# Feeding the FFN's input through transposing DMA loads instead of TensorE transposes

## The edit

The normalisation's output goes to DRAM as tokens by features, straight from xn2b, which now has two buffers. The TensorE transposes of it (tensor_x2T) and VectorE's copies (vector_x2f) are gone. Each FFN group's input is loaded by eight transposing transfers of 512 tokens by 128 features each, with one semaphore per group buffer in place of four. The transposes of k (tensor_kT), which use the same PSUM bank, now wait for the older reader of that bank. Positions of the loads in SyncE's program stay.

```diff
-    xn2b = sb("xn2b", [128, D], BF16)
-    xn2f = [sb(f"xn2f{i}", [128, D], BF16) for i in range(2)]
+    xn2b = [sb(f"xn2b{i}", [128, D], BF16) for i in range(2)]
...
     def attn_stores(e, c):
...
-        e.wait_ge(s_x2f, c + 1)
+        e.wait_ge(s_x2, c + 1)
         e.dma_start(out=xn2_d[L * c:L * (c + 1), :],
-                    in_=xn2f[c % 2][:, :]).then_inc(d_n[c % 2], 16)
+                    in_=xn2b[c % 2][:, :]).then_inc(d_n[c % 2], 16)
...
     def fx_load(e, g):
-        for j in range(4):
-            c = 4 * g + j
-            e.dma_start(out=fxn2[g % 2][:, :].rearrange("q (s t) -> q s t", s=KSL)
-                        [:, :, 128 * j:128 * (j + 1)],
-                        in_=xn2_d[L * c:L * (c + 1), :].rearrange(
-                            "q (s t) -> q s t", s=KSL)).then_inc(d_fx[g % 2][j], 16)
+        for k in range(KSL):
+            e.dma_start_transpose(out=fxn2[g % 2][:, 512 * k:512 * (k + 1)],
+                                  in_=xn2_d[512 * g:512 * (g + 1), 128 * k:128 * (k + 1)]
+                                  ).then_inc(d_fx[g % 2], 16)
...
     def tensor_kT(e, c):
-        if c:
-            e.wait_ge(s_x2f, c)
-        elif XT[c]:
+        if XT[c]:
             e.wait_ge(s_xnf, XT[c][0] + 1)
+        elif c:
+            e.wait_ge(s_S, c)
...
-    def tensor_x2T(e, c):
-        e.wait_ge(s_x2, c + 1)
...
-        for k in range(KSL):
-            ins = e.transpose(tbb[:, 128 * k:128 * (k + 1)], xn2b[:, 128 * k:128 * (k + 1)],
-                              idn[:, :])
-        ins.then_inc(s_tx2, 1)
...
     def tensor_slot(e, s):
         tensor_P(e, s, 1)
-        if s:
-            tensor_x2T(e, s - 1)
         fill(5)
...
-    def vector_x2f(e, c):
-        e.wait_ge(s_tx2, c + 1)
-        if c >= 2:
-            e.wait_ge(d_n[c % 2], 16 * (c // 2))
-        e.tensor_copy(out=xn2f[c % 2][:, :], in_=tbb[:, :]).then_inc(s_x2f, 1)
...
     def vector_fx(e, g):
-        for j in range(4):
-            e.wait_ge(d_fx[g % 2][j], 16 * (g // 2 + 1))
+        e.wait_ge(d_fx[g % 2], 16 * KSL * (g // 2 + 1))
...
     def scalar_x2(e, c):
-        if c:
-            e.wait_ge(s_tx2, c)
-        e.activation(out=xn2b[:, :].rearrange("q (j k r) -> q k j r", j=8, k=8),
+        if c >= 2:
+            e.wait_ge(d_n[c % 2], 16 * (c // 2))
+        e.activation(out=xn2b[c % 2][:, :].rearrange("q (j k r) -> q k j r", j=8, k=8),
```

More of the change, by code:

```diff
@@ L266, in build @@
                                                sem("s_b3"), sem("s_v3"), sem("s_p3"))
-    s_x2, s_tx2, s_x2f = sem("s_x2"), sem("s_tx2"), sem("s_x2f")
+    s_x2 = sem("s_x2")
     d_dqi = [sem(f"d_dqi{i}") for i in range(3)]
@@ L277, in build @@
     d_b2 = sem("d_b2")
-    d_fx = [[sem(f"d_fx{i}{j}") for j in range(4)] for i in range(2)]
+    d_fx = [sem(f"d_fx{i}") for i in range(2)]
     d_mi = [sem(f"d_mi{j}") for j in range(3)]
@@ L432, in sync_ffn @@
             e.wait_ge(d_n[b], 16 * 8)
-        e.wait_ge(s_tx2, NCH)
         for c in range(3):
@@ L694, in tensor_ffn @@
                     e.wait_ge(s_y, 2 * NCH)
-                if N == NF + 10:
-                    tensor_x2T(e, NCH - 1)
                 if N >= NF + 3:
@@ L751, in vector_prog @@
             vector_dequant2(e, m)
-        vector_x2f(e, NCH - 1)
         for m in range(4, 32 - NQ2E):
@@ L924, in vector_slot @@
         fill(3)
-        if s:
-            vector_x2f(e, s - 1)
         vector_pe(e, s, 1)
```

## The program it belongs to

```python
# layer 0, first half: a gated linear recurrence over the tokens, between two normalisations
h  = _layernorm(x)
xn = _layernorm(h) * ln_g + ln_b
w, k, v, r = sigmoid(xn @ Wx @ Ww + bw), xn @ Wk, xn @ Wv, sigmoid(xn @ Wr)   # 16 heads of 64
state = (1 - w)[..., None] * state + k[..., None] * v[..., None, :]           # per token
y  = einsum('bhd,bhde->bhe', r, state) @ Wo
u  = x + _layernorm(y)
# second half: an FFN with int weights (128 rows per scale) between two normalisations
n2 = _layernorm(_layernorm(u)) * ln_gamma + ln_beta
z  = silu(n2 @ dequant(fc1_q) + fc1_bias) @ dequant(fc2_q) + fc2_bias         # 1024 -> 4096 -> 1024
out = u + _layernorm(_layernorm(u) + 0.5 * z)
```

## The kernel as it stood

| what | before |
|---|---|
| median of 3 runs | 952.94 us (952.63 to 953.74) |
| the profiled execution's own time | 953.08 us |
| span of its slowest core (8 cores: 943.8 to 951.5) | 951.5 us |
| TensorE matmul busy (PE) | 883.5 us, 93% |
| VectorE busy (DVE) | 445.1 us, 47% |
| ScalarE busy (ACT) | 367.1 us, 39% |
| GpSimd busy (POOL) | 266.9 us, 28% |
| DMA | 137.61 MB, mean 145 GB/s |

### Profiler output for the unedited kernel

One profiled execution on the slowest core, in us unless ns is written; L12 is line 12 of the kernel. 1 busy time (PEld: TensorE's weight loads), 2 busy tenths in 40 slices (PEclk: granted clock), 3 DMA queues, 4 the chain that ended last, 5 costly groups with the idle time before them and its releaser, 6 DMA issues.

```text
span 951.5 us, 18408 instructions; the slowest of 8 cores (943.8 to 951.5 us)
## 1 busy us (share of the span) xinstructions
PE 883.5 (93%) x6280; PEld 468.4 (49%) x6280; DVE 445.1 (47%) x868; ACT 367.1 (39%) x595; POOL 266.9 (28%) x309
## 2 busy tenths in 40 slices
PE   2688389999999999999889999999999999999996
PEld 1246146666666666665544444444444444444442
DVE  5330278888888888867674245200322003210123
ACT  0236137475757565665643311144012420044111
POOL 2164423333333333322220016210234003420041
PEclk9999679999999999999979999999999999999999
DMA  8999744555455554447978982130012201210011
GB/s 234 323 310 247 251 156 145 178 179 166 153 171 178 170 148 144 152 146 244 253 257 252 318 270 89 45 89 1 23 67 85 49 1 45 89 44 1 1 66 45
DMA packets 56535, 137.61 MB, mean 145 GB/s; under 512 B 21978, under 2 KB 22106, under 8 KB 55292
## 3 DMA queue, kind: packets, MB, share of 16 engines
q1 hardware_dynamic: 56380, 136.29, 46.0%
q0 software_dynamic: 64, 0.13, 0.1%
HBM read 102.98 MB, written 33.69 MB: 144 GB/s over the span
## 4 chain that ended last, share of the span: by engine, by line
PE 73%; DVE 9%; DMA 9%; issue 5%; POOL 1%; ACT 1%; SPq 1%; DVEq 0%; POOLq 0%; ACTq 0%
PE pb L715 23%; PE up L681 15%; PE op L681 7%; PE pb L547 7%; PE pb L518 6%; PE pb L532 6%; DMA wsp<-Wo 3%; DVE xn_fm L780 3%; PE up L559 2%; DMA wsp<-Wk 2%; DMA wsp<-Wr 1%; DMA wsp<-Wv 1%; DMA wsd<-Ww 1%; DVE bn L860 1%; DVE ktil L810 1%
## 5 line engine op out<-in xcount | busy, mean ns | idle before, releaser
L715 PE MATMUL pb<-fw,fh 128*128 128x512 bf16 x1024 | 221.7, 379 | 0.0
L715 PEld LDWEIGHTS pb<-fw,fh 128*128 128x128 bf16 x1024 | 100.2, 98 | 120.8
L681 PE MATMUL up<-fxn,fw 128*128 128x512 bf16 x664 | 150.5, 379 | 0.0
L958 DVE SCALAR_TENSOR_TENSOR ft<-pb,ft 128x512 f32<-128x512 f32 x32 | 22.1, 690 | 235.1 <-PE pb L715 231.0
L681 PEld LDWEIGHTS up<-fxn,fw 128*128 128x128 bf16 x664 | 64.9, 98 | 78.1
L1100 ACT ACTIVATE fh<-up,b1col 128x512 bf16<-128x512 f32 x83 | 57.0, 687 | 102.0 <-PE up L681 102.0
L1116 ACT ACTIVATE fo<-ft,rs 128x1024 f32<-128x1024 f32 (+1 forms) x17 | 20.1, 1187 | 181.5 <-POOL rs L1229 181.5
L681 PE MATMUL op<-fxn,fw 128*128 128x512 bf16 x328 | 77.5, 379 | 0.0
L1046 ACT ACTIVATE Eb<-up 128x454 bf16<-128x454 f32 x128 | 63.0, 546 | 37.3 <-PE up L559 37.3
L1219 POOL TENSOR_SCALAR rs<-mv 128x1 f32<-128x1 f32 x16 | 3.9, 245 | 238.6 <-DVE mv L968 238.5
L886 DVE SCALAR_TENSOR_TENSOR dqw<-dqi,sc 128x1024 bf16<-128x1024 int32 x48 | 58.3, 1217 | 10.2 <-DMA dqi<-q 10.2
(11 more groups left out here) (107 smaller groups left out, 1185.3 us busy)
## 6 DMA issues: line engine op xcount, KB each, us to landing
dqi<-q SPq DMA_DIRECT2D x58, 512.0 KB, 5.7
w_d<-dqw SPq DMA_DIRECT2D x48, 256.0 KB, 3.0
xb<-x SPq DMA_DIRECT2D x16, 512.0 KB, 3.8
xr<-x SPq DMA_DIRECT2D x16, 512.0 KB, 4.7
u_d<-xr SPq DMA_DIRECT2D x16, 512.0 KB, 6.3
fw<-w_d SPq DMA_DIRECT2D x4, 2048.0 KB, 12.5
fu<-u_d SPq DMA_DIRECT2D x16, 512.0 KB, 4.1
out<-fo SPq DMA_DIRECT2D x15, 512.0 KB, 2.9
```

What stands on the lines that cost most here:

```text
L681: ins = e.matmul(bank, fw1[:, c0:c0 + 128], fx[:, 512 * k:512 * (k + 1)], start=(k == 0), stop=(k == KSL - 1), skip_group_check=True)
L715: ins = e.matmul(pb[i % 4], fh[:, 512 * k + 128 * j:512 * k + 128 * (j + 1)], fw2[:, D * k + 512 * hf:D * k + 512 * (hf + 1)], start=(k == ...
L958: e.scalar_tensor_tensor(out=tl, in0=pb[i % 4], scalar=0.5, op0=ALU.mult, in1=tl, op1=ALU.add).then_inc(s_t, 1)
```

## On the chip

Faster: a run takes 0.78% less time than it did.

The changed kernel takes 946.38 us (median, 944.51 to 946.56), against 953.34 us for the kernel before: ratio 0.9922, 95% interval 0.9905 to 0.994, so about 7 us faster. The forecast was 942.5 us, with a range of 939 to 960.

The account below looks back on a forecast made before the run. TensorE was taken to set the pace in the recurrence. Transposes and idle time (9.5 us) plus masking waits (1.5 us) gave about 11 us; the forecast was written 952.9 - 10.5 = 942.5 us, range 939 to 960.

Parts of the forecast that it names:

- slow transposing loads: Rival at the end of slot 14: loads hold VectorE until 496, 15 us lost against 11 gained, about 957 us; slower 0.31.
- What the transposes cost: TensorE in the recurrence: eight transposes hold it 0.44 us a slot, after 0.23 us idle for the PSUM bank.
- That every slot gains it: Fifteen recurrence slots and the last chunk in the FFN: 15 x 0.44 + 2.5 + 0.44 = 9.5 us gained.
- VectorE's copies: Late slots: 0.68 us copies stand ahead of masking TensorE waits 4.3 us for; 1.5 us of that comes back.
- The sum: Whole kernel: 9.5 us from transposes and idle plus 1.5 us from masking waits, a gain of about 11 us.
- That the transposing loads fit: Group 0's loads, issued from 457.11, are wanted at 481.05; if through in under 24 us, nothing of them shows.
- The feared 39 us: Rival's issue time for group 0's transposing loads, three times the plain ones'; kernel about 957 us, slower given 0.31.
- the estimate of 42 us: Group load: 32 blocks one after another at the skill page's 1309 ns each, which would put the kernel at 960 us.

## Afterwards

### Why the prediction was right, and its gain too large by half

The kernel became faster because TensorE, which sets the pace of the recurrence, no longer does eight transposes per slot. With those transposes alone put back (their result unread), the kernel took 951.59 us, within the noise of the kernel before (ratio 0.999, 0.9977 to 1.0004); without them 946.38 us. It became faster by less than forecast because, in every second slot, TensorE now waits for ScalarE instead: with that wait removed the kernel took 941.68 us. The forecast was 942.5 us, a gain of 10.5 us, and 7.0 us came. The range, 939 to 960 us, was drawn for slow transposing loads; it was not drawn for the wait that took the missing gain.

- **What the transposes cost.** The forecast took 0.44 us of transposes a slot and 2.5 us in all of idle time ahead of them, 0.23 us at a time: 0.67 us in a usual slot. From one group's start to the next block's start the traces show 1.54 us with them and 0.81 us without, 0.73 us less, and even slots of 25.02 us with the transposes alone put back and 24.29 us without. This term was right to about a tenth.
- **That every slot gains it.** This step failed, and it is where the missing gain went. The forecast counted fifteen slots alike. The odd slots 3 to 13 gave up 0.6 us together (151.1 to 150.5), the even slots 2 to 12 gave 4.7 us (150.5 to 145.8). In odd slots TensorE's fill is a projection of r, and ScalarE first does the three activations on such an R block and only then evicts (copies out) the output half whose PSUM bank TensorE writes next. The transposes used to fill that time; without them TensorE waits for the eviction, 0.6 us in a usual odd slot and 7.4 us over the recurrence, where the kernel before waited 1.4 us. With the eviction moved ahead of the R block in the odd slots the changed kernel took 941.68 us and odd slots 24.29 us; the same move in the kernel before left it at 952.86 us. With ScalarE out of the way, the change is worth 952.86 - 941.68 = 11.2 us: the gain of about 11 us that was forecast is there, and some 4.7 us of it (946.38 - 941.68) had turned into a new wait.
- **VectorE's copies.** The forecast gave 1.5 us for taking 0.68 us copies from ahead of VectorE's masking of a product (pev), which TensorE waits for in the late slots. With the transposes back and the copies still out, the kernel's time leaves this term between nothing and 2 us. The trace of that kernel shows where it lies: TensorE's waits for the masking went from 4.3 to 3.2 us, the late slots 12 and 14 became 0.5 to 0.6 us shorter, and usual even slots 0.12 us (25.14 to 25.02 us), which the forecast did not have. The size was about right.
- **The sum.** The terms add up to 11.0 us; the forecast took 10.5 us from the time before and gave no reason for the rest.
- **That the transposing loads fit.** Right. The eight of group 0 are issued over 16.32 us and have landed 4.2 us before VectorE needs them; with plain loads in their place the kernel took 945.75 us (ratio to the kernel before 0.9933, 0.9913 to 0.9952), against 946.38 us (0.9922, 0.9905 to 0.994). The feared 39 us did not come. The Trainium skill's page "VectorE: DVE Perf Modes", section "The three transpose paths", gives 1309 ns for a 128x128 bf16 block through the DMA; the estimate of 42 us for the 32 blocks of a group one after another does not agree with this trace, which has all 32 from first issue to last landing in 471.8 - 452.65 = 19.1 us.
- **The end of the kernel.** Not in the forecast: from the last FFN matmul to the end of the span the changed kernel takes 9.48 us, before it was 8.82 us; the cause stays open.

### What to carry to other kernels

Work taken off the engine that sets the pace is worth its full time only where the next thing that engine needs is ready; list, for each kind of stage apart, what the engine's next group waits on and how much slack that has, before multiplying a saving by the number of stages. Here the slack was in ScalarE's program order: an eviction that frees a PSUM bank stood behind three activations that could wait, and moving one call was worth 4.7 us after the change and nothing that could be measured before it. A transposing load off the path can replace transposes on the pacing engine at no cost that could be measured here, if it is issued early enough: 1 MB took 19.1 us from first issue to last landing, and VectorE wanted it 23.3 us after the first issue.

### What the runs showed of the hardware

The transposing loads land at the pace at which they are issued: of the eight for group 3, with one other 512 KB load beside them, seven held SyncE's queue for 1.26 us each, and the last four landed 1.3 us apart. All have one size, so how the issue time grows with size is not shown. From first issue to last landing they took 739.47 - 727.37 = 12.1 us, where in the kernel before four plain loads of the same data took 743.57 - 734.53 = 9.0 us beside a like load. The Trainium skill's page "Advanced Engine Details and Errata", section "X-Bar Transpose (TRN2)", has transposing DMAs as fast as regular ones; that does not hold for this pattern, by a third. In crowded slot 14 the two came closer, 19.1 us against 17.0 us.

The transposing loads do not show in the count of bytes read from HBM. The profile's count has, after the change and with plain loads in their place:

```profile
HBM read 98.78 MB, written 33.69 MB: 140 GB/s over the span
```

```profile
HBM read 102.98 MB, written 33.69 MB: 145 GB/s over the span
```

The difference, 4.20 MB, is to the rounding the size of the four groups' input (2048 x 1024 x 2 bytes).

The last stores land later in every kernel without the transposes: 9.5 us from the last matmul to the end in the three kernels without them, 8.8 to 8.9 us in the three with them, whichever loads they use. In the traces of the two kernels the last store is issued 6.45 us behind the last matmul both times, and takes 2.7 us to land after the change and 2.1 us before. Why is open, and no run tested it.
